# Attention and feed-forward block on one core: TensorE's side work ahead of the context product

## The diff under test

The call of the context product, `weighted(s.i, kt)`, moves from before the side work of its key tile to behind it. Nothing else changes.

```diff
@@ block.tensor, slot(s), for kt in range(KT)
                         scores(s.i, s.par, kt + 1)
                     elif s.more:
                         scores(s.i + 1, 1 - s.par, 0)
-                    weighted(s.i, kt)
                     if kt == 0:
                         project_qk(s.i, 3)
                     if kt == 0 and s.pre:
                         transpose_xn(s.i)
                     if kt == 1 and s.pre:
                         project_v(s.i, 0)
                     if kt == 1 and s.tail:
                         transpose_y(o, SIDE0)
                     if kt == 2 and s.pre:
                         project_v(s.i, 1)
                     if 2 <= kt <= 4 and s.qk:
                         project_qk(s.i + 1, kt - 2)
                     if kt == 3 and s.tail:
                         feed_k(o, SIDE0)
                     if kt == 4 and s.tail:
                         feed_r(o, SIDE0)
                     if kt == 5 and s.tail:
                         feed_v(o, SIDE1)
                     if kt >= 5 and s.post:
                         project_out(n, kt - 5)
+                    weighted(s.i, kt)
```

## What the kernel has to compute

```python
q = einsum('bsd,hpd->bhsp', ln(x), q_w) + q_b      # k and v alike
scores = einsum('bhqp,bhkp->bhqk', q, k) / sqrt(64)
attn = softmax(scores, axis=2)
ctx = einsum('bhqk,bhkp->bqhp', attn, v)
x = x + ln(ctx.reshape(b, s, 1024) @ l_w.T + l_b)
y = ln(x); y_prev = y shifted by one token
xr, xk = mu_r * y + (1 - mu_r) * y_prev, mu_k * y + (1 - mu_k) * y_prev
out = x + ln(sigmoid(xr @ W_r) * (square(relu(xk @ W_k)) @ W_v))
```

## The kernel as it stood

| | before |
|---|---|
| time, median of 3 | 2932.48 us (2930.97 to 2933.05) |
| profiled execution | 2933.67 us |
| its span | 2931.9 us |
| granted TensorE clock | 0.987 |
| PE busy | 2833.7 us (97%) |
| DVE busy | 2132.2 us (73%) |
| ACT busy | 1766.3 us (60%) |
| POOL busy | 1088.0 us (37%) |

### Its profile

One profiled execution on the slowest core, in us unless ns is written; L12 is line 12 of the kernel. 1 busy time (PEld: TensorE's weight loads), 2 busy tenths in 40 slices (PEclk: granted clock), 3 DMA queues, 4 the chain that ended last, 5 costly groups with the idle time before them and its releaser, 6 DMA issues.

```text
span 2931.9 us, 57373 instructions
## 1 busy us (share of the span) xinstructions
PE 2833.7 (97%) x15872; PEld 1639.2 (56%) x15872; DVE 2132.2 (73%) x3444; ACT 1766.3 (60%) x3142; POOL 1088.0 (37%) x1534
## 2 busy tenths in 40 slices
PE   7999999999999999999999999999999999999966
PEld 5444455555555555555555555555555555555555
DVE  5565567777777777777777777777777777677767
ACT  3666666666666666666666666666666666666631
POOL 1222233343343343343343343343343343344334
PEclk9999999999999999999999999999999999999987
DMA  5223242332332332332332332332332332222211
GB/s 153 84 78 84 77 110 72 98 96 71 98 96 71 96 97 71 96 97 71 96 98 71 96 90 78 95 98 71 86 106 71 94 98 77 74 77 81 65 56 41
DMA packets 273512, 251.76 MB, mean 86 GB/s; under 512 B 35248, under 2 KB 223792, under 8 KB 273200
## 3 DMA queue, kind: packets, MB, share of 16 engines
q1 hardware_dynamic: 197680, 209.14, 25.5%
q10 hardware_dynamic: 75776, 41.95, 4.8%
HBM read 108.41 MB, written 75.50 MB: 63 GB/s over the span
## 4 chain that ended last, share of the span: by engine, by line
PE 49%; DVE 27%; issue 16%; ACT 3%; POOL 1%; ACTq 1%; DVEq 1%; DMA 1%; SPq 0%; POOLq 0%
PE side L925 18%; PE context L976 17%; PE score L966 13%; DVE neg_max L741 10%; DVE mix L775 4%; ACT e_ring L576 3%; DVE stats L704 3%; DVE mix L780 2%; DVE gate L796 1%; DVE c_hi L695 1%; DVE x L765 1%; POOL v_scaled L441 1%; DVE att L757 1%; PE context L925 1%; DVE att L710 1%
## 5 line engine op out<-in xcount | busy, mean ns | idle before, releaser
L576 ACT ACTIVATE e_ring<-score,neg_max 128x1024 f32<-128x1024 f32 x1024 | 1133.8, 1112 | 769.8 <-DVE neg_max L741 766.7
L741 DVE TENSOR_REDUCE neg_max<-score 128x1 f32<-128x1024 f32 x1024 | 1203.8, 1217 | 267.3 <-PE score L966 267.3
L976 PE MATMUL context<-e_ring,v_scaled 128*64 128x512 f32 x4096 | 992.1, 605 | 24.4 <-POOL v_scaled L441 21.8
L441 POOL TENSOR_TENSOR v_scaled<-v_pair,e_inv 128x128 f32<-128x128 f32 x512 | 207.9, 406 | 1178.2 <-DVE e_inv L746 1145.3
L976 PEld LDWEIGHTS context<-e_ring,v_scaled 128*64 128x64 f32 x4096 | 248.5, 136 | 510.1 <-issue 428.3
L966 PE MATMUL score<-q_hi,k_hi 64*128 64x512 f32 x1024 | 457.6, 447 | 5.6 <-ACT e_ring L576 3.3
L966 PE MATMUL score<-q_hi,kx_hi 64*128 64x512 f32 x1024 | 457.8, 447 | 1.9
L966 PE MATMUL score<-q_lo,k_hi 64*128 64x512 f32 x1024 | 400.4, 391 | 0.0
L966 PE MATMUL score<-q_lo,kx_hi 64*128 64x512 f32 x1024 | 400.3, 391 | 0.0
L966 PE MATMUL score<-q_hi,k_lo 64*128 64x512 f32 x1024 | 399.5, 390 | 0.0
L966 PE MATMUL score<-q_hi,kx_lo 64*128 64x512 f32 x1024 | 399.4, 390 | 0.0
(11 more groups left out here) (158 smaller groups left out, 4864.9 us busy)
## 6 DMA issues: line engine op xcount, KB each, us to landing
kx_hi<-k_hi SPq DMA_DIRECT2D x256, 128.0 KB, 2.3
kx_lo<-k_lo SPq DMA_DIRECT2D x256, 128.0 KB, 2.4
v_pair<-v_scr SPq DMA_DIRECT2D x64, 512.0 KB, 4.0
c_scr<-c_out ACTq DMA_DIRECT2D x64, 512.0 KB, 3.2
c_in<-c_scr SPq DMA_DIRECT2D x64, 512.0 KB, 3.6
v_scr<-v_out SPq DMA_DIRECT2D x60, 512.0 KB, 3.2
w_raw<-in_wqk SPq DMA_DIRECT2D x128, 128.0 KB, 2.6
x_n<-in_x SPq DMA_DIRECT2D x64, 128.0 KB, 2.7
```

What stands on the lines that cost most here:

```text
L441: pool.tensor_tensor(v_scaled[:, kt % 2, :].rearrange("p (h c) -> p h c", h=2), v_pair[:, s.par, kt, :].rearrange("p (h c) -> p h c", h=2) ...
L576: act.activation(e_ring[:, (2 * kt + h) % 4, :], score[h][:, :], ACT.Exp, bias=neg_max[:, kt % 2, h:h + 1], accum_out=e_sum[:, kt % 2, h:h ...
L741: dve.reduce_max(neg_max[:, kt % 2, h:h + 1], score[h][:, :], AX.X, negate=True).then_inc(max_done, 1)
L976: mm = pe.matmul(context[head_rows(h), halves(c)], v_scaled[:, kt % 2, head_rows(h)], e_ring[:, (2 * kt + h) % 4, halves(c)], start=kt == ...
```

## Forecast, written ahead of the run

TensorE was taken to bound the kernel; 2932 us plus 104 us (85 for 47 full slots, 14 for the last eight, 5 for the first nine) gave 3036 us, predicted as 3035 us, range 2985 to 3065.

## On the chip

Change in run time: +4.1%.

| | before | after |
|---|---|---|
| time, median | 2932.77 us | 3053.21 us (3050.18 to 3055.48) |
| ratio, 95% interval | 1 | 1.0411 (1.0393 to 1.0429) |
| profiled execution, span | 2933.67, 2931.9 us | 3051.04, 3049.2 us |
| granted TensorE clock | 0.987 | 0.983 |
| PE busy | 2833.7 us (97%) | 2852.9 us (94%) |

A forecast was written before the change was run, and what follows sets the result against it.

The forecast's parts named there:

- TensorE bounds the kernel: Steady slots: TensorE's products follow almost without a gap; the context product's whole wait for scaled values, 24.4 us, is all removable.
- The transpose of x_n will wait 1.6 us: Key tile 0: projection ends at about 1201.5, TensorE waits 1.6 us for the normalised tile, the ready context product stuck behind.
- The transpose of att will wait 0.6 us more: Key tile 1: scores about 1.7 us later, normalised att near 1209.0, not 1208.27; TensorE would transpose at 1208.5: 0.6 us more.
- A full slot loses 2.2 less 0.4, so 1.8 us: 47 slots with both transposes: 2.2 us of waits less some 0.4 us of vanishing scaled-value waits, 1.8 us each, 85 us.
- The first nine slots lose 0.6 us each, 5 us: First nine slots: transpose of x_n alone and less VectorE work ahead, 0.6 us each, 5 us.
- The last eight slots lose 1.7 us each, 14 us: Last eight slots: transpose of att alone, 1.7 us each, 14 us.
- Behind the stalls nothing gives the time back: Behind key tile 1 the side work has its inputs early, so nothing gives back the 1.8 us per full slot.
- The other side: Side-result consumers unblocked 1.9 us earlier, VectorE's chain pulls forward, context waits vanish: about 2908 us; faster by over 0.2%: 0.04.

## Review

### Why the prediction was right, where a term was mis-sized, and where a reason was wrong

The measured outcome was a slowdown from 2932.8 to 3053.2 us; 3035 us had been forecast. Its main cause: TensorE works in program order, and the context product, whose inputs were ready, was put behind side work whose inputs VectorE delivers later. A slot is one sequence and pair of heads, with eight key tiles; 47 of the 64 slots, called full here, hold both the transpose of a normalised input tile x_n (key tile 0) and that of a normalised attention tile att (key tile 1). In these TensorE stands 1.5 us ahead of the transpose of x_n and 0.5 us ahead of that of att. With the context product put back ahead of these two transposes the kernel took 2954.3 us, and with it ahead of all side work at key tiles 0 to 2 alone 2927.3 us, so the loss lies in the side work of these key tiles. For the full slots the forecast had the right reason and nearly the right size (85 us of the 120); for the last eight slots it had a fair size by luck, with another reason behind it.

Point by point, where a key tile's time is that from the start of its scores to the start of the next:

- **TensorE bounds the kernel, and the new order can remove at most the 24.4 us that the context product waits for scaled values.** Right: that wait is 0.0 us after. The part that arrives is smaller, 47 times the 0.28 us by which key tile 3 shrank, 13 us.
- **The transpose of x_n will wait 1.6 us, since VectorE's normalisation does not become earlier.** Right. The wait was 1.49 us and key tile 0 grew by 1.69 us. VectorE had its inputs no sooner because its own order, maxima first, hangs on the score products. That the place in VectorE's order is what counts was tested: with the normalisation moved between the two maxima and TensorE's order unchanged the kernel took 3019.6 us, 34 less. The Trainium skill says in "DVE: scalar operands, raw-bit mode, write accounting and state across instructions", section 5, that VectorE's queue is one in-order queue. The trace agrees: the normalisation never goes ahead of the 2.36 us of maxima that stand before it in the program.
- **The transpose of att will wait 0.6 us more.** Right: 0.49 us of wait, a key tile 0.59 us longer. The two times that it was worked out from, 1209.0 and 1208.5, lie 0.5 us apart and not 0.6. With the scores 1.69 us later, the normalised att ended 0.7 us later, as forecast (means of the full slots). The two waits are one chain, not two prices: with the context product ahead of the first transpose only, the second wait rose from 0.49 to 0.92 us, the value projection began to wait some 0.4 us for VectorE, and the kernel still took 3006.3 us, where adding up would have given 2963.
- **A full slot loses 2.2 less 0.4, so 1.8 us; 47 of them 85 us.** A little small: 1.94 us and 91.2 us. The small waits that vanish are worth 0.28 us, not 0.4.
- **The first nine slots lose 0.6 us each, 5 us.** Mis-sized. Slots 1 to 8 lost 8.9 us, 1.1 each. The term was scaled from a full slot without a row of these slots. TensorE waited 0.98 us for x_n in them (mean). There is hardly less VectorE work ahead of the maxima than in a full slot: they start 1.8 us behind the start of the scores at key tile 0, against 2.0 in a full slot and 1.0 at key tile 1, where VectorE is free.
- **The last eight slots lose 1.7 us each, 14 us, by the stall ahead of the transpose of att.** The sum came out near (11.8 us in seven slots and 4.4 in the last, 16.2 together), but by luck: the mechanism was another. The stall of 2.08 us comes, but the slot gives most of it back at key tile 3, where TensorE already waited 1.3 us before, for scaled values held up by VectorE's token mix: the one slot of the first seven at full clock lost 0.28 us. The other six lost about 1.9 us each, because the granted clock fell to between 0.78 and 0.89 over the step that holds the stall, in some also the one behind it, and the eight context matmuls took, for one, 2.80 us instead of 1.94. With the context product put back ahead of the transpose of att alone, that stall fell to 0.2 us, another of 1.6 us appeared a key tile later, the granted clock stayed at 1.00, and these slots took 42.42 us in place of 44.03, against 42.34 before the change. The last slot lost 3.5 us in the step with the stall (granted clock 0.78) and 1.0 us at key tile 3, where TensorE waits 1.7 us for the low part of the mix. Of this chip's two levels, 1.2 and 2.4 GHz, TensorE was thus at the lower one for a part of these steps. The Trainium skill, "TensorE: Matmul & The Clock Gate", under "What's actually happening", says that the throttled state is the default and activity releases it; the trace agrees, as the clock fell behind idle time and came back under dense work.
- **Behind the stalls nothing gives the time back.** True in key tiles 4 to 7 of the full slots (20.28 us before, 20.24 after), not in key tile 3, which gives back 0.28 us in the full slots and 1.4 us in slots 56 to 62.
- **The other side: side results come out earlier, VectorE pulls forward, 2908 us.** It did not happen. VectorE's chain hangs on the scores and their exponentials; from the start of the scores of key tile 0 to the end of x_n's normalisation it took 4.68 us in both kernels (means of the full slots).

With the context product ahead of both transposes but behind all other side work, the kernel is still 21.5 us slower than before, and a part of that stays open. Key tile 1 is 0.42 us longer, and the value projection starts 0.40 us late for VectorE's low part of x_n, though small terms go both ways beside it and no kernel moved that projection alone. Key tiles 0 and 2 are 0.14 us longer each; what makes them so was not traced. Nor was it tried to keep the clock up with the stall in place, so that the price of the clock rests on the slots that happened to keep it.

### What to carry to other kernels

On an engine that works in order, put first what is ready: a product with ready inputs is also the cover that gives another engine time to finish the next one's. Before moving it, look in the trace for the end of each input of what will now come first, and subtract what stood ahead of it; here the normalised x_n ended 1.6 us behind the time at which TensorE would reach its transpose, which told the sign and most of the size. Do this for each kind of slot and each piece of side work in turn, as removing one wait uncovers the next of the same chain; and do not expect a later wait to charge a stall twice, but look at the clock behind it.

### What the runs showed that was not expected

- A stall of 2.08 to 2.17 us on TensorE ahead of the transpose of att, in slots 56 to 62, was followed by a lower granted clock in six of seven slots and not in the seventh, with the same instructions around it; in two variants that keep this stall it was seven of seven and five of seven. In full slots, stalls of 1.49 us left the clock at 1.00, and so did stalls of 1.6 us in slots 56 to 62 with the context product put back ahead of that transpose.
- The clock can cost more than the stall: 0.28 us for the one, 1.6 us for the other, in slots 56 to 62. In the last slot of the kernel with the context product ahead of both transposes, a wait of 2.06 us of TensorE for the low part of the mix went with a granted clock of 0.71 over that step and 10.24 us in place of 6.09.
- Each time the context product was put back ahead of one wait, the next result of the chain was met: the value projection its low part of x_n (some 0.4 us), the q/k projection its split weights (1.6 us in slots 56 to 62), the feed-forward product the low part of the mix (up to 2.1 us).
- With the context product late at key tiles 3 to 7 only, the kernel was 0.17% faster than before (0.08 to 0.26%), and lost some 3 us of that in one step of the last slot.
